# Predicated copies within one table in place of copies onto prepared first choices, in a sampled convolution on one core

## The diff under test

The four planes of sel go. The choice is made in the table itself: choose_x copies onto M, D and M_NEXT from the same planes one column further on, where ox is positive; choose_y copies onto M from M_NEXT and onto V from V one row further on, where oy is positive. hsel and msel are now names of the planes D + ROW and M. The masks are pos, Relu of o. What has to be copied ahead is only M_NEXT, the rows of M one further on, as choose_x works on both: ACT does it for each image (next_rows), in a run of 287 elements, waiting for s_dif of the image to be 2. SP's first choices are gone, so that all loads are issued first and the stores follow. For image 0, both tables are written by VectorE with both_ways and mixed_run, and POOL's vertical(0) is gone.

```diff
-SEL = V + TABLE
-SIZE = SEL + 4 * PLANE
-RUN = PLANE - 2
-COPIED = 1
+SIZE = V + TABLE
+RUN = PLANE - 1
...
-        sel = tab[:, :, SEL:].rearrange("p b (i r j) -> p b i r j", i=4, j=ROW)[:, :, :, :, 0:J]
-        mlow, hsel, msel, vsel = (sel[:, :, i] for i in range(4))
+        def plane(first):
+            return tab[:, :, first:first + PLANE].rearrange("p b (r j) -> p b r j", j=ROW)[:, :, :, 0:J]
+
+        hsel, msel = plane(D + ROW), plane(M)
...
-            first_choices(1)
-            load_point(3)
-            load_conv(3)
-            first_choices(2)
-            load_point(4)
-            load_conv(4)
-            for b in range(3, 6):
-                first_choices(b)
-            store(0)
-            first_choices(6)
-            store(1)
-            store(2)
-            first_choices(7)
-            for b in range(3, B):
+            for i in range(3, len(LOADS)):
+                load_point(i)
+                load_conv(i)
+            for b in range(B):
                 store(b)
...
-                nc.gpsimd.tensor_tensor(msel[:, b], msel[:, b], vsel[:, b], ALU.add).then_inc(s_adds, 1)
+                nc.gpsimd.tensor_tensor(msel[:, b], msel[:, b], plane(V + 1)[:, b], ALU.add).then_inc(s_adds, 1)
...
-                onto = blocks(b - 1, SEL + PLANE, SIZE + PLANE, 2, ROW)
-                added = blocks(b - 1, SEL + 2 * PLANE, SIZE + PLANE, 2, ROW)
+                onto = blocks(b - 1, D + ROW, SIZE + M - D - ROW, 2, ROW)
+                added = blocks(b - 1, M, SIZE + V + 1 - M, 2, ROW)
...
-            pool.wait_ge(s_xb[0], 16)
-            pool.wait_ge(s_xc, 1)
-            vertical(nc.gpsimd, 0)
             tables(1)
...
-            def first_choices(b):
-                act.wait_ge(s_dif[b], 3)
-                nc.scalar.activation(sel[:, b, 0:3], blocks(b, ROW + 1, ROW, 3, 2 * ROW), ACT.Copy).then_inc(s_cop, 1)
-
-            def first_vertical(b):
+            def next_rows(b):
+
                 act.wait_ge(s_dif[b], 2)
-
-                nc.scalar.activation(vsel[:, b], v_of(b)[:, 1:, 1:J + 1], ACT.Copy).then_inc(s_cop, 1)
+                nc.scalar.activation(tab[:, b, M_NEXT:M_NEXT + RUN], tab[:, b, M + ROW:M + ROW + RUN], ACT.Copy)\
+                  .then_inc(s_next, 1)
...
-                nc.scalar.activation(neg[:, b % NEG_BANKS].rearrange("p y n -> p (y n)"), o, ACT.Relu, scale=-1.0).then_inc(s_neg, 1)
+                nc.scalar.activation(pos[:, b % POS_BANKS].rearrange("p y n -> p (y n)"), o, ACT.Relu).then_inc(s_pos, 1)
...
             normalise(1)
-            first_choices(0)
-            first_vertical(0)
+            next_rows(0)
...
                 for i in NORMALISED.get(b, ()):
                     normalise(i)
+                if b < LAST:
+                    next_rows(b + 1)
                 if 0 <= b - 2 < SAVED:
                     save(b - 2)
...
-                if b < COPIED:
-                    dve.wait_ge(s_cop, 2 * b + 2)
-                    there = blocks(b, ROW, ROW, 3, 2 * ROW)
-                else:
-                    dve.wait_ge(s_init[b], 48)
-                    there = blocks(b, M, TABLE_STEP, 3, ROW)
-                dve.wait_ge(s_neg, b + 1)
-                return mark(nc.vector.copy_predicated(sel[:, b, 0:3], signs(b, 1).to_broadcast([P, 3, R, J]), there))
+                dve.wait_ge(s_next, b + 1)
+                dve.wait_ge(s_pos, b + 1)
+                return mark(nc.vector.copy_predicated(blocks(b, M, TABLE_STEP, 3, ROW), signs(b, 1).to_broadcast([P, 3, R, J]),
+                                                      blocks(b, M + 1, TABLE_STEP, 3, ROW)))
...
-                return mark(nc.vector.copy_predicated(sel[:, b, 2:4], signs(b, 0).to_broadcast([P, 2, R, J]),
-                                                      blocks(b, SEL, V + 1 - SEL, 2, ROW)))
+                return mark(nc.vector.copy_predicated(blocks(b, M, V + 1 - M, 2, ROW), signs(b, 0).to_broadcast([P, 2, R, J]),
+                                                      blocks(b, M_NEXT, V + 1 + ROW - M_NEXT, 2, ROW)))
...
-                nc.vector.tensor_tensor(sel[:, b, 1:3], ox, sel[:, b, 1:3], ALU.mult).then_inc(s_prod, 1)
+                both = blocks(b, M, TABLE_STEP, 2, ROW)
+                nc.vector.tensor_tensor(both, ox, both, ALU.mult).then_inc(s_prod, 1)
...
-            horizontal(nc.vector, 0)
-            dve.wait_ge(s_dif[0], 2)
-            mixed(nc.vector, 0)
+            both_ways(nc.vector, 0)
+            dve.wait_ge(s_dif[0], 1)
+            mixed_run(nc.vector, 0)
```

More of the change, by code:

```diff
@@ L47 @@
 V = M_NEXT + PLANE
-SEL = V + TABLE
-SIZE = SEL + 4 * PLANE
-RUN = PLANE - 2
-COPIED = 1
+SIZE = V + TABLE
+RUN = PLANE - 1
 BANKS = 5
-NEG_BANKS = 2
+POS_BANKS = 2
 COEF_BANK = (4, 3), (4, 4)
@@ L124, in sampled_conv @@
         ps = ctx.enter_context(nc.psum_tensor("ps", [P, BANKS, 2, N], F32))
-        neg = ctx.enter_context(nc.psum_tensor("neg", [P, NEG_BANKS, 2, N], F32))
+        pos = ctx.enter_context(nc.psum_tensor("pos", [P, POS_BANKS, 2, N], F32))
         base_bank = ctx.enter_context(nc.psum_tensor("base_bank", [P, 2, R, J], F32))
@@ L153, in sampled_conv @@
         s_conv = sem("s_conv")
-        s_neg = sem("s_neg")
+        s_pos = sem("s_pos")
         s_off = sem("s_off")
-        s_cop = sem("s_cop")
-        s_init = [sem(f"s_init{b}") for b in range(B)]
+        s_next = sem("s_next")
         s_base = [sem(f"s_base{b}") for b in range(B)]
@@ L266, in _ @@
                 sp.wait_ge(s_fbout, 16 * B)
[L268 to L286, removed]
         def both_ways(on, b):
@@ L406, in signs @@
                 act.wait_ge(s_conv, b + 1)
-                if b >= NEG_BANKS:
-                    act.wait_ge(s_prod, b - NEG_BANKS + 1)
+                if b >= POS_BANKS:
+                    act.wait_ge(s_prod, b - POS_BANKS + 1)
                 o = ps[:, b % BANKS].rearrange("p y n -> p (y n)")
-                nc.scalar.activation(neg[:, b % NEG_BANKS].rearrange("p y n -> p (y n)"), o, ACT.Relu, scale=-1.0).then_inc(s_neg, 1)
+                nc.scalar.activation(pos[:, b % POS_BANKS].rearrange("p y n -> p (y n)"), o, ACT.Relu).then_inc(s_pos, 1)
             def save(b):
@@ L502, in choose_x @@
             def choose_x(b):
-                if b < COPIED:
-                    dve.wait_ge(s_cop, 2 * b + 2)
-                    there = blocks(b, ROW, ROW, 3, 2 * ROW)
-                else:
-                    dve.wait_ge(s_init[b], 48)
-                    there = blocks(b, M, TABLE_STEP, 3, ROW)
-                dve.wait_ge(s_neg, b + 1)
-                return mark(nc.vector.copy_predicated(sel[:, b, 0:3], signs(b, 1).to_broadcast([P, 3, R, J]), there))
+                dve.wait_ge(s_next, b + 1)
+                dve.wait_ge(s_pos, b + 1)
+                return mark(nc.vector.copy_predicated(blocks(b, M, TABLE_STEP, 3, ROW), signs(b, 1).to_broadcast([P, 3, R, J]),
+                                                      blocks(b, M + 1, TABLE_STEP, 3, ROW)))
             def choose_y(b, x_chosen):
                 dve.wait_ge(s_dve, x_chosen)
-                return mark(nc.vector.copy_predicated(sel[:, b, 2:4], signs(b, 0).to_broadcast([P, 2, R, J]),
-                                                      blocks(b, SEL, V + 1 - SEL, 2, ROW)))
+                return mark(nc.vector.copy_predicated(blocks(b, M, V + 1 - M, 2, ROW), signs(b, 0).to_broadcast([P, 2, R, J]),
+                                                      blocks(b, M_NEXT, V + 1 + ROW - M_NEXT, 2, ROW)))
             def signs(b, yx):
-                return neg[:, b % NEG_BANKS, yx:yx + 1].rearrange("q y (r j) -> q y r j", j=J).bitcast(U32)
+                return pos[:, b % POS_BANKS, yx:yx + 1].rearrange("q y (r j) -> q y r j", j=J).bitcast(U32)
             def take_ox(b, y_chosen):
```

## The computation

```python
offsets = conv(gn(x), W_off, padding='SAME')        # (8, 64, 32, 32)
offs = offsets.reshape(B * C, H * W, 2)
coords = offs + grid                                # then clipped to the picture
y0, y1, x0, x1 = floor(cy), ceil(cy), floor(cx), ceil(cx)
v_t = v_lt + fy * (v_rt - v_lt)
v_b = v_lb + fy * (v_rb - v_lb)
out = x + (v_t + fx * (v_b - v_t))
```

## Where the time went without the edit

| | |
|---|---|
| Median of three runs | 50.59 us (50.43 to 51.09) |
| The profiled execution | 50.48 us, of which the span from the first to the last instruction is 48.3 us |
| Mean granted TensorE clock | 0.894 of full |
| Busy, share of the span | PE 66%, DVE 72%, ACT 53%, POOL 58% |
| DMA queue of SP | 10.98 MB, 66.6% of 16 engines' span, 21 of its issues from tab to tab |
| Chain that ended last, by what | DMA 29%, SP's queue 17%, DVE 16%, POOL 14%, issue 13% |

### Its profile

How to read it: one execution, slowest core, us unless ns; L and a number is a source line. 1 busy time by engine, 2 the same in 40 slices (tenths; PEclk the granted TensorE clock), 3 DMA queues, 4 the chain that set the end, 5 groups by cost and what they waited for, 6 DMA issues and landing times.

```text
span 48.3 us, 459 instructions
## 1 busy us (share of the span) xinstructions
PE 31.9 (66%) x74; PEld 12.1 (25%) x74; DVE 34.8 (72%) x69; ACT 25.4 (53%) x46; POOL 28.0 (58%) x44
## 2 busy tenths in 40 slices
PE   0999378999999999899599600999999100000010
PEld 0334052434364334053044000533341000000000
DVE  2219238999899995796009999999539999999020
ACT  3800000639979259494000793984198982639900
POOL 3000515899999913998995039999994054650000
PEclk9999999999999999999999999955699999655555
DMA  0399999995899999999991991009969800303500
GB/s 0 139 333 249 269 362 359 400 398 202 296 234 350 342 382 341 323 343 355 353 311 66 330 335 52 0 12 304 327 229 369 298 6 0 111 4 109 193 24 0
DMA packets 8274, 11.00 MB, mean 228 GB/s; under 512 B 720, under 2 KB 6736, under 8 KB 8272
## 3 DMA queue, kind: packets, MB, share of 16 engines
q1 hardware_dynamic: 8272, 10.98, 66.6%
HBM read 4.81 MB, written 1.05 MB: 121 GB/s over the span
## 4 chain that ended last, share of the span: by engine, by line
DMA 29%; SPq 17%; DVE 16%; POOL 14%; issue 13%; ACTq 3%; ACT 3%; PE 0%; POOLq 0%; DVEq 0%
DMA tab<-tab 19%; DMA xb<-x_point 10%; POOL tab L293 6%; DVE tab L516 5%; POOL tab L298 4%; SPq L205 4%; SPq L230 4%; DVE res L543 3%; ACTq L70 3%; SPq L200 3%; DVE tab L511 3%; ACT wx L427 2%; SPq L227 2%; DVE tab L531 2%; DVE tab L527 2%
## 5 line engine op out<-in xcount | busy, mean ns | idle before, releaser
L678 PE MATMUL ps<-xc,wt 128*128 128x512 f32 x48 | 25.8, 685 | 3.8 <-POOL xc L311 3.6
L678 PEld LDWEIGHTS ps<-xc,wt 128*128 128x128 f32 x48 | 9.2, 201 | 19.0 <-issue 11.5
L511 DVE COPY_PREDICATED tab<-neg,tab 128x768 f32<-128x768 uint32 x8 | 9.2, 1146 | 5.2 <-DMA tab<-tab 5.1
L341 POOL TENSOR_TENSOR tab<-tab 128x512 f32<-128x512 f32 x6 | 7.8, 1306 | 6.7 <-DVE tab L527 4.9
L385 ACT ACTIVATE xc<-xr,shift,coef 128x512 f32<-128x512 f32 x7 | 5.6, 808 | 6.4 <-DVE gain L490 6.4
L293 POOL TENSOR_TENSOR tab<-xb 128x612 f32<-128x612 f32 x7 | 8.8, 1256 | 0.2 <-DMA xb<-x_point 0.2
L402 ACT ACTIVATE base_bank<-xb,shift,gain 128x256 f32<-128x256 f32 x7 | 4.0, 569 | 8.2 <-DVE res L543 8.2
L516 DVE COPY_PREDICATED tab<-neg,tab 128x512 f32<-128x512 uint32 x8 | 6.6, 823 | 0.1
L410 ACT ACTIVATE neg<-ps 128x512 f32<-128x512 f32 x8 | 4.6, 570 | 3.9 <-PE ps L678 3.9
L660 PE MATMUL ps<-warm 128*128 128x512 bf16 x16 | 5.1, 479 | 1.2 <-DVE warm L463 1.2
L686 PE MATMUL base_bank<-ones,over 128*1 128x1 f32 x2 | 0.2, 163 | 8.5 <-DVE over L589 8.5
(11 more groups left out here) (42 smaller groups left out, 22.1 us busy)
## 6 DMA issues: line engine op xcount, KB each, us to landing
tab<-tab SPq DMA_DIRECT2D x14, 286.0 KB, 3.1
xr<-x_conv SPq DMA_DIRECT2D x3, 512.0 KB, 5.9
xs<-x SPq DMA_DIRECT2D x4, 256.0 KB, 3.9
y<-res SPq DMA_DIRECT2D x8, 128.0 KB, 2.1
tab<-tab SPq DMA_DIRECT2D x7, 143.0 KB, 3.1
xb<-x_point SPq DMA_DIRECT2D x3, 324.0 KB, 5.3
xr<-x_conv SPq DMA_DIRECT2D x2, 256.0 KB, 4.1
xb<-x_point SPq DMA_DIRECT2D x2, 162.0 KB, 4.3
```

What stands on the lines that cost most here:

```text
L341: nc.gpsimd.tensor_tensor(onto, onto, added, ALU.add).then_inc(s_adds, 1)
L511: return mark(nc.vector.copy_predicated(sel[:, b, 0:3], signs(b, 1).to_broadcast([P, 3, R, J]), there))
L678: ins = nc.tensor.matmul(ps[:, b % BANKS].rearrange("p q n -> p (q n)"), wt[:, dx, :], xc[:, b, :, dx:dx + W].rearrange("p r (j q) -> p q ...
```

## Measured

The edit saved 6.2% of the run time.

The changed kernel takes 47.26 us (median of 10 runs, 47.06 to 48.47) against 50.50 for the kernel before in the same comparison: a ratio of 0.9377, 95% interval 0.9345 to 0.941. The ratio leaves out the slower executions of either kernel (of the changed one 48.06 and 48.47 us), so it is not the quotient of the two medians. Its profiled execution took 47.37 us, 3.11 less than the profiled one before, and its span is 45.3.

What follows compares the result with a forecast made beforehand. VectorE's loop, stretched by 5.1 us of DMA waits, was taken as the bound. POOL's pace (1.5), ACT's queue (1.15) and the opening (0.15) take some back; choose_x(7) moves 2.4: 50.48 - 2.4 = 48.1 us, range 47.1 to 49.4.

Steps and rivals of the forecast that it cites:

- What bounds: VectorE's loop is the backbone, 3.00 us per undisturbed round, stretched by 5.1 us of waits for SP's copies before choose_x.
- The predicated copies: choose_x and choose_y on VectorE, written onto the table itself, were taken to cost no change: 1.97 us the pair.
- p: Extra time per image of the shifted in-place copies on VectorE; taken as no change, up to 0.2 us in the range.
- Rival 1: Shifted in-place copies on VectorE are dearer by p per image: no gain at p = 0.63, 53.4 us at 1.0; 5%.
- The opening: Image 0's tables on VectorE and POOL's tables(1) take turns; mixed_run(0) ends at 10.76, choose_x(0) moves by +0.15 us.
- The other bound: At the start, VectorE and POOL don't take turns; mixed_run(0) ends at about 9.35 + 0.4, choose_x(0) up to 0.7 us earlier.
- POOL's pace: In the middle images POOL's rounds of 3.49 us, not VectorE's 3.00, set the pace, taking 1.5 us of the waits.
- ACT's queue: next_rows(7) waits at its head, delaying limits, bases(4) and signs(7); choose_x(7) at 36.5, taking 1.15 us of the waits.
- Rival 2: Waits at the head of ACT's queue resolve earlier and don't bind: choose_x(7) at 35.35, time 46.9 us; 7%.
- The rest is tied to it: Everything after choose_x(7) moves with it, so its 2.4 us earlier start comes off span and time: 45.9 and 48.1 us.
- rival 3: TensorE's granted clock at the 1.2 GHz level slows conv(6) and conv(7): choose_x(7) at 39.2, time 50.8 us; 5%.
- rival 4: Early loads on SP slow xr's load 2: normalise(2) up to 4 us late, choose_x(1) loses about 2.9, time 51.0; 3%.

Runs made afterwards that it cites:

- run 6: The kernel before, with loads 3 and 4 issued ahead of all first choices and the copies inside SBUF kept: 51.22 us, ratio 1.032.
- run 5: The changed kernel with loads 3 and 4 held on SP until the mixed tables of images 1 and 2 are written: 47.25 us, ratio 0.9392.
- run 7: The changed kernel with POOL's tables(1) held until VectorE has written both tables of image 0: 47.61 us, ratio 0.9635.
- run 10: The changed kernel with 21 one-element-per-partition copies inside SBUF issued by SP behind the loads: 47.79 us, ratio 0.955.
- run 2: The changed kernel without POOL's zeroing of rows for images 4 to 7, TensorE waiting for the normalised image instead: 46.27 us, ratio 0.925.
- run 1: The changed kernel with next_rows(7) moved behind bases(4) instead of ahead of the two limits: 46.03 us, ratio 0.9157.
- run 3: The changed kernel with POOL writing image 4's tables ahead of its first add, later rounds one image further ahead: 47.20 us, ratio 0.9376.
- Runs 8 and 9: The changed kernel with table V one element on, or instead planes M, D + ROW and M_NEXT 300 elements further apart: 47.64 and 47.40 us.

## Looking back

### Why the prediction was right, and where it was off

- **What bounds.** The waits for DMAs held the chain, and without them choose_x(2) follows take_ox(1) at once (19.02 behind 18.42). Run 6 shows that it was the copies and not the order of the loads; run 5 that the loads are free here.
- **The predicated copies** cost the same in place, one column or row apart: p is nil (1132 and 811 ns). Rival 1 falls. The difference of the two means, 321 ns for 256 elements, is 1.25 ns an element (before, 1146 and 823 ns, 1.26). This agrees with what was said beside the two-port rule of the Trainium skill (VectorE: DVE Perf Modes, Walkthrough: Mode 2×_2P): there was no faster mode to lose.
- **next_rows**: 441 ns a piece, forecast 0.43.
- **The opening** came out right by luck. mixed_run(0) ended at 10.84 (10.76 forecast) and choose_x(0) began at 12.38 (12.22 and 0.15), but this trace had begun normalise(0) 0.38 later. Counted from there, the opening became 0.22 shorter, not 0.15 longer: the term had the wrong sign. Left out was that POOL's vertical(0) goes, beside which shift of images 0 to 3 had taken 0.47 us; it takes 0.17 now. That the two engines take turns in mixed_run(0) is shown by run 7 (alone, 0.48 us), but run 10 shows that it depends on when a load lands. The other bound, choose_x(0) 0.7 earlier, was out of reach: where mixed_run(0) took 0.48, choose_x(0) waited for its signs (0.52 and 0.30 us, runs 7 and 10).
- **Turns in a second place.** The Trainium skill (SBUF — State Buffer, Who interferes with whom) says that a VectorE instruction with two SBUF inputs contends with a GpSimd instruction that reads SBUF, under an exclusive lock, and that issue order decides who blocks; the traces agree. I had applied it in one place only: shift of images 4 to 7 reads two SBUF inputs as well, and at 16.82 it met POOL's mixed table (16.70 to 17.40) and took 0.61 us, where it had taken 0.40 before. So take_ox(1) ended at 19.10, and the first add began at 19.25 instead of 19.06.
- **POOL's pace.** Shown by run 2. Its size was off: I kept the add at 1.31 us and it takes 1.22, so rounds are 3.40, not 3.49. From the first add to the fifth that is 0.36 less, which the 0.19 by which the first add was late partly offsets: 32.85 against the forecast 33.02.
- **ACT's queue.** Shown by run 1, at 1.2 us against the 1.15 forecast. Rival 2 falls: the wait was there. From next_rows(7) to signs(7) it took 2.63 instead of 2.76, as the limit of 1024 with its reading took 1.09 where I had 1.20. So choose_x(7) is at 36.21 instead of 36.5.
- **"The rest is tied to it"** is the step that missed: from choose_x(7) to the flag it held within 0.03, but behind the flag 0.30 us more went, and 0.11, within its scatter, outside the span. It goes with the kernel and not with the execution: the two traces with first choices on SP, before and run 6, end 1.73 us behind the flag, the changed kernel and its ten variants 1.35 to 1.43. It lies in SP's wait for TensorE's queue where the program closes: 0.7 us in those two traces, 0.3 to 0.4 in the others. Why that wait became shorter is open; run 10 (0.3) excludes the number of SP's DMAs.
- **TensorE's clock and the loads.** The granted clock was 1.00, the 2.4 GHz level, in the stretch 31 to 35 us, which holds conv(7), and TensorE's gap before it was 0.26 us; rival 3 falls, and rival 4 with run 5.

47.26 lies 0.84 below the forecast 48.1 and inside the range; 0.3 of it are POOL's add and ACT's limit less the late first add, 0.4 what went behind the flag and outside the span, and 0.1 the median against the profiled execution. The opening does not show in this account, as its wrong sign and the later start of the trace cancel.

### What to carry to other kernels

When a wait goes, work out round by round which engine has the longest round next, and then what stands in the queue behind each wait that the change adds: here 5.1 us of waits gave 2.7, because POOL's round of 3.4 and one wait at the head of ACT's queue took the rest, and both could be read off before. A wait put into an engine's list belongs behind the work that doesn't need it (1.2 us for one line moved). Short VectorE instructions on SBUF, even of four elements, can last as long as whatever POOL has just begun (1.27 us beside 1.24 in run 3), so look at what runs on POOL at that moment before moving work into its idle time.

### What was not expected of the hardware

- A TENSOR_SCALAR with one SBUF input and four elements per partition was held up for the length of a POOL instruction: 1.27 us instead of 0.16 in run 3, 0.73 in runs 7 and 10. The Trainium skill (SBUF — State Buffer, Who interferes with whom) counts tensor_scalar among the operations that can take the shared pair when they run in a two-port mode; these rows agree, though none shows in which mode it ran. In each, gain's recorded start is 0.01 us ahead of POOL's, so the records do not tell who came first.
- POOL's double add takes 1.22 us instead of 1.31 on the new tables, and add_vertical alone 0.66 instead of 0.74 while add_both stays at 0.74. Runs 8 and 9 exclude two causes; which it is stays open.
- With 21 tiny DMAs more, the time outside the span was 2.55, 2.44, 2.14 and 2.34 us in four executions (run 10), against 2.06 to 2.16 for the changed kernel. The kernel before, with 21 large ones, had 1.84 to 2.24, so the number alone does not make it.
